# The shared expert's down-projection in three f16 passes instead of one f32 matmul

### What does this kernel compute?

```python
def geglu(x, w1, w2, w3):
    return gelu(x @ w1) * (x @ w2) @ w3          # 256 -> 1024 -> 256
shared = geglu(xf, w1s, w2s, w3s)                # all 4096 tokens
idx = argmax(xf @ Wg)
for e in range(8):
    y = geglu(xf, W1[e], W2[e], W3[e])
    final = final + where(idx == e, y, 0)
return shared + final

x = x + layernorm(attn_ref(layernorm(x)))        # wkv scan, channel mix
x = x + layernorm(ffn_ref(layernorm(x)))
```

### What does the change do?

The product of gate and up is no longer written to an f32 tile `sh`. VectorE writes it in place into the two `gu` buffers, ScalarE copies it to the high f16 half of `sh_s`, GpSimd subtracts to get the low half, and TensorE multiplies in three passes. `w3s` becomes a tenth weight piece: loaded to a staging buffer, split by ScalarE and VectorE in step 1, where before it was loaded once in f32. The gelu two groups later now waits for GpSimd's subtraction, as the buffer is in use until then.

```diff
--- before.py
+++ after.py
@@ -124,7 +124,7 @@
         mixed2 = relu_k
         kf_s = sb("kf_s", [2, FT, CH], F16)
         kf = kf_s.rearrange("p h f n -> p (h f n)").bitcast(F32).rearrange("p (f n) -> p f n", f=FT)
-        sh = sb("sh", [FT, CH])
+        sh_s = sb("sh_s", [2, FT, CH], F16)
         rows = [sb(f"rows{b}", [TT, ROW]) for b in range(2)]
         xf_s = sb("xf_s", [2] + chan, F16)
         gu = [sb(f"gu{b}", [2, CH]) for b in range(GUS)]
@@ -188,17 +188,16 @@
                   for n, w in (("kT", "k"), ("vT", "v"), ("rT", "r"), ("oT", "o"), ("frT", "fr"))]
         pieces.append((tiles(a["gate"]), CT, E, flat(w_gate)))
         pieces.append((tiles(a["fkT"]), CT, F, flat(w_fk)))
-        for m, n in enumerate(("w1s", "w2s")):
-            pieces.append((tiles(a[n]), CT, F, shared_w[:, m]))
-        shared_dn = shared_w[:, 2].rearrange("p h n -> p (h n)").bitcast(F32).rearrange("p (f n) -> p f n", f=FT)
+        for m, n in enumerate(("w1s", "w2s", "w3s")):
+            pieces.append((tiles(a[n]), (CT, CT, FT)[m], (F, F, C)[m], shared_w[:, m]))
         N_OWN = len(pieces)
         NEEDS_KVR, NEEDS_ATT, NEEDS_FFN, NEEDS_SHARED = 3, 4, 7, 9
 
-        OWN_HI = {(-2, 0): (0, 3), (-1, 2): (3, 5), (0, 0): (5, 7), (1, 1): (7, 9)}
-        OWN_LO = {(-2, 0): (0, 3), (-1, 1): (3, 5), (0, 0): (5, 7), (1, 1): (7, 9)}
-        OWN_LOADS = {(-1, 0): (5, 7), (0, 0): (7, 9)}
-
-        OWN_BUFFER = [0, 1, 2, 3, 4, 0, 1, 3, 4]
+        OWN_HI = {(-2, 0): (0, 3), (-1, 2): (3, 5), (0, 0): (5, 7), (1, 1): (7, 9), (1, 2): (9, 10)}
+        OWN_LO = {(-2, 0): (0, 3), (-1, 1): (3, 5), (0, 0): (5, 7), (1, 1): (7, 9), (1, 2): (9, 10)}
+        OWN_LOADS = {(-1, 0): (5, 7), (0, 0): (7, 10)}
+
+        OWN_BUFFER = [0, 1, 2, 3, 4, 0, 1, 3, 4, 2]
         own_raw = raw + [c.rearrange("p h n -> p (h n)").bitcast(F32) for c in cut]
 
         def own_pieces(when, i, part=0):
@@ -282,7 +281,6 @@
             for n in range(5):
                 load_own(n)
             sp.dma_start(w_fv[:], tiles(a["fvT"])).then_inc(S("fv_in"), 16)
-            sp.dma_start(shared_dn, tiles(a["w3s"])).then_inc(S("sh_dn_in"), 16)
 
             def zeros_behind_tokens():
 
@@ -512,15 +510,10 @@
                     if not on(c2):
                         return
                     if at_step(i, 2):
-                        pe.wait_ge(S("sh_dn_in"), 16)
+                        pe.wait_ge(S("piece_lo"), N_OWN)
                     wait(pe, S("x3a"), c1 + 1 if on(c1) else NC)
-                    for t in range(TT):
-                        for f in range(FT):
-                            if t == 0 and f % 2 == 0:
-                                wait(pe, S("gu"), PAIRS * c2 + f // 2 + 1)
-                            m = pe.matmul(yp[1][:, t, :], sh[:, f, t * P:(t + 1) * P], shared_dn[:, f, :],
-                                          start=(f == 0), stop=(f == FT - 1))
-                    m.then_inc(S("sh_dn_mm"), 1)
+                    token_major(yp[1], sh_s, lambda s, k: shared_w[:, 2, s, k * C:(k + 1) * C], FT, "sh_dn_mm",
+                                lambda g: wait(pe, S("sh_lo"), PAIRS * c2 + g + 1))
 
                 projection(0)
                 transpose_normed2()
@@ -727,9 +720,16 @@
                 def gelu(g):
                     if on(c2):
                         wait(act, S("sh_gate_mm"), PAIRS * c2 + g + 1)
-                        wait(act, S("gu"), PAIRS * c2 + g + 1 - GUS)
+                        wait(act, S("sh_lo"), PAIRS * c2 + g + 1 - GUS)
                         act.activation(gu[g % GUS][:], up[(3 + 2 * g) % 4][:], ACT.Gelu,
                                        scale=1 / WS).then_inc(S("gelu"), 1)
+
+                def sh_hi(g):
+                    if on(c2):
+                        wait(act, S("gu"), PAIRS * c2 + g + 1)
+                        wait(act, S("sh_dn_mm"), c2)
+                        act.activation(sh_s[:, 0, 2 * g:2 * g + 2, :], gu[g % GUS][:],
+                                       ACT.Copy).then_inc(S("sh_hi"), 1)
 
                 def rw_hi():
                     if on(c0):
@@ -776,7 +776,7 @@
                         wait(act, S("sh_dn_mm"), c2 + 1)
                         wait(act, S(f"scattered{p}"), 16 * TT * (h - 1))
                         act.activation(rows[p][:, :, SHARED:SHARED + C], yp[1][:], ACT.Copy,
-                                       scale=1.0).then_inc(S("y_sh"), 1)
+                                       scale=1 / (WS * HS)).then_inc(S("y_sh"), 1)
 
                 own(0)
                 xn2T_norm()
@@ -796,7 +796,9 @@
                     ln0(i + 1, 1 - p)
                 relu_up(0)
                 square(0)
+                sh_hi(0)
                 xnT_norm()
+                sh_hi(1)
                 relu_up(1)
                 sigmoid()
                 square(1)
@@ -805,11 +807,13 @@
                 square(2)
                 relu_up(3)
                 square(3)
+                sh_hi(2)
                 late_hi()
                 mix_hi(0)
                 mix_hi(1)
                 gelu(3)
                 rw_hi()
+                sh_hi(3)
                 own(2)
                 early_hi()
                 if at_step(i, NC + 1):
@@ -1142,8 +1146,7 @@
                     if on(c2):
                         wait(dve, S("gelu"), PAIRS * c2 + g + 1)
                         wait(dve, S("sh_up_mm"), PAIRS * c2 + g + 1)
-                        wait(dve, S("sh_dn_mm"), c2)
-                        dve.scalar_tensor_tensor(out=sh[:, 2 * g:2 * g + 2, :], in0=up[(4 + 2 * g) % 4][:], scalar=1 / WS,
+                        dve.scalar_tensor_tensor(out=gu[g % GUS][:], in0=up[(4 + 2 * g) % 4][:], scalar=HS / WS,
                                                  in1=gu[g % GUS][:], op0=ALU.mult,
                                                  op1=ALU.mult).then_inc(S("gu"), 1)
 
@@ -1475,6 +1478,12 @@
                         wait(pool, S("val"), c0 + 1)
                         pool.tensor_tensor(now[:], ex[:, E_NOW], val[:], ALU.mult).then_inc(S("now"), 1)
 
+                def sh_lo(g):
+                    if on(c2):
+                        wait(pool, S("sh_hi"), PAIRS * c2 + g + 1)
+                        pool.tensor_tensor(sh_s[:, 1, 2 * g:2 * g + 2, :], gu[g % GUS][:],
+                                           sh_s[:, 0, 2 * g:2 * g + 2, :], ALU.subtract).then_inc(S("sh_lo"), 1)
+
                 def mix_lo(m):
                     if on(i + 1):
                         wait(pool, S("mix_hi"), 3 * (i + 1) + m + 1)
@@ -1528,9 +1537,13 @@
                 delta2_of()
                 inverse0()
                 now_of()
+                sh_lo(0)
                 delta_of()
+                sh_lo(1)
+                sh_lo(2)
                 mix_lo(0)
                 mix_lo(1)
+                sh_lo(3)
                 inverse2()
                 offset2()
                 inverse1()
```

### What did one profiled run look like?

How to read it: one execution, slowest core, us unless ns; L and a number is a source line. 1 busy time by engine, 2 the same in 40 slices (tenths; PEclk the granted TensorE clock), 3 DMA queues, 4 the chain that set the end, 5 groups by cost and what they waited for, 6 DMA issues and landing times.

```text
span 1058.6 us, 27568 instructions
## 1 busy us (share of the span) xinstructions
PE 951.7 (90%) x9542; PEld 851.5 (80%) x9542; DVE 745.6 (70%) x1679; ACT 565.9 (53%) x966; POOL 523.2 (49%) x738
## 2 busy tenths in 40 slices
PE   3275999999999999999999998836999999999994
PEld 2164888888888888888888887736999999999994
DVE  6889998998998998999999874521444444444443
ACT  5376677677686686677677654302333333333331
POOL 5445466466456556556546412103455555545553
PEclk9588999999999999999999999977999999999998
DMA  7020341441341332332333413488677877585620
GB/s 268 21 90 11 139 161 42 140 161 51 138 149 57 142 138 67 142 129 75 134 129 121 160 41 120 155 340 287 208 236 230 290 258 236 175 281 179 202 59 21
DMA packets 84128, 158.32 MB, mean 150 GB/s; under 512 B 5421, under 2 KB 62894, under 8 KB 78960
## 3 DMA queue, kind: packets, MB, share of 16 engines
q1 hardware_dynamic: 32560, 74.87, 20.0%
q10 hardware_dynamic: 46960, 65.85, 19.2%
q0 software_dynamic: 4560, 16.98, 4.2%
HBM read 178.31 MB, written 52.64 MB: 218 GB/s over the span
## 4 chain that ended last, share of the span: by engine, by line
PE 55%; DVE 11%; ACT 10%; issue 6%; POOL 3%; DMA 2%; SPq 2%; ACTq 1%; POOLq 0%; DVEq 0%
PE up L320 11%; PE up L322 11%; PE up L321 11%; PE yp L521 5%; ACT ex L675 4%; PE yp L320 3%; PE yp L322 3%; PE yp L321 3%; PE yp L495 3%; PE yp L498 3%; DVE er L1018 2%; ACT L731 2%; DVE mixed L948 2%; DMA w_split<-arena 1%; DVE arena L923 1%
## 5 line engine op out<-in xcount | busy, mean ns | idle before, releaser
L320 PE MATMUL up<-mix_s,arena 128*128 128x128 f16 x1248 | 212.3, 220 | 0.6 <-DVE mix_s L1348 0.5
L321 PE MATMUL up<-mix_s,arena 128*128 128x128 f16 x1248 | 212.3, 220 | 0.0
L322 PE MATMUL up<-mix_s,arena 128*128 128x128 f16 x1248 | 212.2, 220 | 0.0
L322 PE MATMUL up<-xf_s,arena 128*128 128x256 f16 x512 | 140.4, 274 | 0.0
L321 PE MATMUL up<-xf_s,arena 128*128 128x256 f16 x512 | 140.3, 274 | 0.0
L320 PE MATMUL up<-xf_s,arena 128*128 128x256 f16 x512 | 140.2, 274 | 0.0
L1562 POOL TENSOR_TENSOR kf_s<-ex,kf_s 128x512 f16<-128x512 f32 x78 | 90.1, 1156 | 85.7 <-ACT kf_s L885 85.6
L1353 DVE SCALAR_TENSOR_TENSOR ex<-up,ex 128x512 f32<-128x512 f32 x78 | 53.9, 691 | 101.5 <-ACT ex L879 98.5
L320 PEld LDWEIGHTS up<-mix_s,arena 128*128 128x128 f16 x1248 | 122.5, 98 | 1.3 <-DVE mix_s L1348 0.9
L321 PEld LDWEIGHTS up<-mix_s,arena 128*128 128x128 f16 x1248 | 122.5, 98 | 0.4
L322 PEld LDWEIGHTS up<-mix_s,arena 128*128 128x128 f16 x1248 | 122.5, 98 | 0.0
(11 more groups left out here) (228 smaller groups left out, 2716.0 us busy)
## 6 DMA issues: line engine op xcount, KB each, us to landing
arena<-w_split ACTq DMA_DIRECT2D x117, 1024.0 KB
arena<-in_W SPq DMA_DIRECT2D x24, 1024.0 KB, 8.2
w_split<-arena SPq DMA_DIRECT2D x24, 1024.0 KB, 8.4
rows<-routed_rows ACTq DMA_DIRECT2D x39, 260.0 KB
routed_rows<-ex SPq DMA_DIRECT2D x8, 1170.0 KB, 13.4
normed<-routed_rows ACTq DMA_DIRECT2D x39, 128.0 KB
x_in<-in_x SPq DMA_DIRECT2D x16, 256.0 KB, 2.8
x_res<-in_x SPq DMA_DIRECT2D x16, 256.0 KB, 2.7
```

The lines of the kernel that those rows point to most:

```text
L320: pe.matmul(out, stat(0), mov(0), start=first, stop=False)
L321: pe.matmul(out, stat(0), mov(1), start=False, stop=False)
L322: return pe.matmul(out, stat(1), mov(0), start=False, stop=last)
```

### How fast was the old version?

| | |
|---|---|
| time, median of 3 (range) | 1061.01 us (1060.3 to 1062.38) |
| the profiled execution: its time, its span | 1060.3 us, 1058.6 us |
| busy over the span: TensorE, VectorE, ScalarE, GpSimd | 90%, 70%, 53%, 49% |
| shared down-projection, f32 matmuls (line 521) | 512 records, busy 114.4 us |
| f16 matmul 128x128 by 128x256: record; distance from one start to the next | 0.27 us; 0.11 us |
| ScalarE copy of 128x512 f32 to f16 | 0.62 us |
| granted TensorE clock in the steady chunk steps | 1.00 |

### What was predicted before the run?

TensorE looked like the limit, but the chain through moments, GpSimd's inverse and ScalarE's xf was taken to hold the step. Sum: 1061.0 - 3.3 - 2 + 1 + 2.3 = 1059; forecast 1058.5 us, range 1046 to 1068.

### Faster or slower?

Run time went up by 0.86%.

| | before | changed |
|---|---|---|
| time, median | 1061.7 us (1060.3 to 1063.68) | 1070.89 us (1069.77 to 1072.08) |
| ratio, 95% interval | | 1.0086 (1.0063 to 1.0107) |
| span of the profiled execution | 1058.6 us | 1069.4 us |
| TensorE, VectorE, GpSimd busy, us | 951.7, 745.6, 523.2 | 932.4, 770.1, 592.8 |

A forecast was written before the change was run, and what follows sets the result against it.

The forecast's parts named there:

- TensorE's saved time would be worth little: Shared down-projection: TensorE gains 1.9 us a step, 30 us in 16 steps if it alone set pace; only 3.3 us forecast.
- the 0.39 us in four steps of seven: Chain to the next step: ScalarE's xf can start 0.39 us earlier in four of seven steps; over 15 steps 3.3 us.
- VectorE beside more GpSimd work would cost 1 us in all: Four added GpSimd subtractions (1.2 to 1.5 us each) a step run beside VectorE's work: estimated +1 us in all.
- The strongest way to slower: Each step's last copy and subtraction come late or slow VectorE's moments: 0.4 us a step, with w3s's split 1068 us.
- VectorE's own list needed no term but that 1 us: VectorE, busy 60.73 of 66 us, got only +1 us for running beside GpSimd, besides 2.27 us once for splitting w3s.
- the split of w3s costs 2.3 us once: Splitting w3s costs VectorE 2.27 us once, in the fill, where it is the busy engine.
- earlier scatters would give 2 us: The earlier shared product y_sh lets the scatters and what follows start sooner: about -2 us in all.

### Why was the prediction wrong?

The main cause: two of the four GpSimd subtractions that the change adds to each step overlap f32 products of VectorE whose operands both lie in SBUF. The subtractions get the low f16 half of the gate-up product, one for each pair of its eight hidden tiles, called groups 0 to 3; those of groups 0 and 2 are the two. VectorE stands still until GpSimd ends. Its product `val` (the time mixing's numerator times the reciprocal of its denominator) grew from 0.68 to 1.51 us on average and `dist` from 0.68 to 1.23, and `er`, which group 0 meets in the other steps, from 0.66 to 1.05. Cutting just these two subtractions to one column, with w3s left unsplit in both kernels, took the ratio to the kernel before from 1.0061 to 0.9962: 10.5 us of 1061. That is rather too little: in the kernel with the cut GpSimd also wrote zeros late in step 0, so that its step 2 started 2.4 us late, and from there to step 15 it gained 12.4 us.

- **That TensorE's saved time would be worth little: right.** It was forecast at 3.3 us for the product itself, since the shared product lies beside the chain over the moments, the inverse and xf. With a quarter of that product left out of the kernel before, 1.8 us of TensorE a step, the kernel became 3.1 us faster (1.3 to 5.0) and not 28. That confirms the size; the 0.39 us in four steps of seven, from which it was worked out, was not measured by itself.
- **That VectorE beside more GpSimd work would cost 1 us in all: wrong, and this is the step that failed.** It was 10.5 us or more. The 1 us came from no row. The trace of the changed kernel shows a full stop: a product begun at 389.24 beside a subtraction that ends at 390.33 itself ends at 390.88, 0.55 us after it, where it takes 0.68 us alone. That is about 1 us for each such meeting, in nearly every step one with group 0's subtraction and one with group 2's. One old meeting went away (`rw_s`, 1.09 us on average before and 0.68 after), so VectorE's products take 1.35 us a step more, of which some 1.0 us shows in the length of a step (39.71 us, and 38.74 with the two cut). By the Trainium skill, "SBUF — State Buffer", section "SBUF: two separate sides", VectorE and GpSimd hold a shared pair of ports as "an exclusive lock, not a bandwidth split", taken by a VectorE operation with two SBUF inputs when the GpSimd operation reads SBUF; the trace agrees, with those 0.55 us twice in one step, and with a reciprocal of one input that took 3.34 us with a subtraction beside it and without.
- **The price could have been read before the change.** In the kernel before, the product `rw_s` took 1.65 us in every second step, where it began beside GpSimd's work on `mix_s`, and 0.68 us in the others.
- **Where it hits: wrong too.** The strongest way to slower was put at the end of the step, in the last copy and subtraction before the inverse, or in the moments beside them. In a step of the changed kernel that subtraction ended at 406.68 us, about when the inverse's moments were ready (406.50), and the moments' sums took 0.42 us with it as without. Cutting it together with group 1's, as much GpSimd work as the other two, left 1071.8 us. So the 1068 us that this way was to give came near the measured time with the wrong mechanism.
- **That VectorE's own list needed no term but that 1 us: wrong.** It was busy 92% of a steady stretch before (243.98 of 264 us, from 226 to 490 us) and 96% after (253.03). Its waits for TensorE there, 12.4 us before, were gone, and the step grew by 0.49 us: its list now sets the pace. Putting only the added copies and subtractions into the kernel before gave 1071.75 us, as slow as the whole change.
- **That the split of w3s costs 2.3 us once: right in the main.** Its one instruction on VectorE took 3.25 us, from 88.96 us on, and not 2.27, as it began inside a subtraction of GpSimd (88.90 to 90.06 us): the same stop. Without load and split the ratio is 1.0061 instead of 1.0086, 2.7 us, and the steps start 2.4 us earlier; the intervals of the two ratios overlap.
- **That earlier scatters would give 2 us: not tested by itself.** With w3s not split and the two subtractions cut the rest of the change gave 4.0 us (0.9962), or up to 2.4 us more but for the zeros written in step 0, where 3.3 + 2 was forecast.

The parts as measured are +10.5 us for the stops, +2.7 for the split and -4.0 for the rest. That they add up to the 9.2 us that the change cost is no check, as they are differences along one row of kernels. A check is the kernel before with only the copies and subtractions added: it lost 0.0090 of 1061 us, 9.5 us (7.0 to 12.2).

Open: why the f16 version without split and without the two subtractions gains more than the kernel before with a quarter less of the product. The intervals of the two ratios (0.9948 to 0.9976, 0.9953 to 0.9988) overlap, but from step 2 to step 15 the first gains 5.3 us on the kernel before and the second 1.9.

### What carries over to other kernels?

Before giving GpSimd more elementwise work, look up in the timeline what VectorE does at that moment: beside an operation with two SBUF inputs count the whole length of the overlap as lost to one of the two (here about 1 us for a 128x512 product), beside a reciprocal or an operation with an input in PSUM expect nothing (here 3.34 us with and without, and 0.66 us with). Look also in the trace at hand for an operation whose time differs from step to step: it may show the price already. When an engine is over 90% busy in a steady step, add the new stops to its own list and compare that list's length with the step, also where its waits look like room. A fill or a constant added for an experiment belongs where its engine has time, and the starts of the steps show whether it does: fills at the start put the first scan off by 1.6 to 5.1 us here, and one late in step 0 still put step 2 off by 2.4 us.

### What did the runs show of the hardware?

- The stop is whole, not a share: the two products ended 0.55 us after GpSimd in the step from 372 to 412 us. GpSimd is stopped too: in that step its subtraction of group 0 took 1.58 us, begun at 388.75 beside a VectorE operation begun at 388.65, and group 2's 1.32 us, where the other two took 1.16 us. By the same section of the Trainium skill whichever starts first holds the ports; the trace agrees with these numbers. Starts within 0.05 us go either way: with GpSimd at 276.05 and VectorE at 276.10 VectorE's product took 1.65 us, with 434.84 and 434.88 it took 0.68 and GpSimd's subtraction 1.75.
- An operation of VectorE with one input in PSUM (`xf_s<-tp,xf_s`, 128x512) took 0.66 us with GpSimd's `delta` operation beside it over its whole length (369.87 us on, inside 369.67 to 370.72); products of that size take 0.68 us alone.
- Equal work taken from one engine was worth 1.0 us a step or nothing, by what stood beside it: 38.74 us a step with groups 0 and 2 cut, 39.74 with 1 and 3 cut.
